# Delta rule in a small graph and mixture network: block solve with PSUM products, PE turns and alternating 64x64 products

### What is the reference?

```python
def step(S, x):
    qt, kt, vt, bt, gt = x
    S = S * jnp.exp(gt)[..., None, None]
    kv = jnp.einsum('bhk,ebhkv->ebhv', kt, S)
    delta = (vt[None] - kv) * bt[..., None]
    S = S + kt[None, :, :, :, None] * delta[..., None, :]
    ot = jnp.einsum('bhk,ebhkv->ebhv', qt * scale, S)
    return (S, ot)
...
gate = _silu((h @ Wg).reshape(Bs, Ls, H, DV))
core = core * jax.lax.rsqrt(jnp.mean(core * core, axis=-1, keepdims=True) + 1e-05)
core = core * o_norm_weight * gate
return core.reshape(Bs, Ls, VDIM) @ Wo
```

### Which lines change?

- The product of each substitution step and the turned matrix Ab now lie in PSUM, not in SBUF. ScalarE's two copies of Ab are gone. VectorE turns the first of the four 32x32 blocks itself, PE the other three.
- The 192 turns of the inverse on PE are gone. One VectorE transposition of 32x32 blocks writes Xf, and a ScalarE copy repeats one block of it.
- The zero-tile matmuls within the substitution and after the merges are gone.
- ScalarE clears those parts of XT that need it, in place of one GpSimd memset; it also makes dbeta. GpSimd no longer waits for the end of the substitution before it multiplies MT.
- The 64x64 products of chunks 0 and 1 (high) alternate with those of chunks 2 and 3 (low). The first solve stands ahead of the last two groups of high products.
- Key turns, gate projection and query products are put in another order and in other banks; VectorE scales the gate by its row before the merges end.

```diff
--- before
+++ after
@@ -86,7 +86,11 @@
 
         S = Sems()
 
-        bank = [ctx.enter_context(nc.psum_tensor(f"bank{i}", [P, 512], F32)) for i in range(8)]
+        bank = [ctx.enter_context(nc.psum_tensor(f"bank{i}", [P, 512], F32)) for i in range(4)]
+        wide = ctx.enter_context(nc.psum_tensor("wide", [P, B * B], F32))
+        bank += [wide[:, 0:512], wide[:, 512:1024]]
+        bank += [ctx.enter_context(nc.psum_tensor(f"bank{i}", [P, 512], F32)) for i in (6, 7)]
+        Ab = wide[:, :].rearrange("p (t s) -> p t s", t=B)
 
         ring = sb("ring", [P, SLOTS * UNIT])
...
@@ -188,9 +192,7 @@
         zrow = ring[:, 0:2 * UNIT].rearrange("p (h t) -> p h t", h=HEADS)
         AT = ring[:, 4 * UNIT:6 * UNIT].rearrange("p (n t) -> p n t", n=HC)
         MT = ring[:, 6 * UNIT:8 * UNIT].rearrange("p (h t) -> p h t", h=HEADS)
-        Ab = F_c[:, :].rearrange("p (t s) -> p t s", t=B)
         Xb = T_n[:, :].rearrange("p (t s) -> p t s", t=B)
-        prodb = F_b[:, 0:B * B // 4]
         T32 = F_b[:, :].rearrange("p (n s) -> p n s", n=HC)
         U = F_c[:, :].rearrange("p (two f) -> p two f", two=2)
...
@@ -358,11 +361,7 @@
                 g.wait_ge(S["kkb"], h + 1)
                 g.tensor_tensor(at_head(h), MT[:, h, :].rearrange("p (c t) -> p c t", c=PC),
                                 kkb[h % 2].rearrange("p (c t) -> p c t", c=PC), ALU.mult).then_inc(S["at_pool"], 1)
-            g.wait_ge(S["scan"], HEADS)
-            g.memset(XT[:, :, :], 0.0).then_inc(S["zeroed"], 1)
-
-
-            g.wait_ge(S["xrow"], B - 1)
+
             for h in range(HEADS):
                 g.wait_ge(S["qk"], h + 1)
...
@@ -479,19 +478,17 @@
                 for _ in range(n):
                     mm(bank[b][:, :], zer[:, 0:P], zer[:, :], start=True, stop=True)
 
-            def x64(c):
+            def low_product(c, h):
 
                 lo, hi = slice(0, 2 * B), slice(2 * B, P)
-                pe.wait_ge(S["t64"], c + 1)
-                pe.wait_ge(S["xt32"], 4)
-                if c >= 2:
-                    pe.wait_ge(S["xt64"], c - 1)
-                for h in range(HEADS):
-                    last = mm(bank[4 + c % 2][lo, h * DH:(h + 1) * DH], Xf[hi, c * HEADS + h, :],
-                              XT[hi, c * HEADS + h, hi], start=True, stop=True)
-                last.then_inc(S["x64_ps"], 1)
-
-
+                return mm(bank[(6, 7, 2, 3)[c]][hi, h * DH:(h + 1) * DH], AT[lo, c * HEADS + h, hi],
+                          Xf[lo, c * HEADS + h, :], start=True, stop=True)
+
+            def high_product(c, h):
+
+                lo, hi = slice(0, 2 * B), slice(2 * B, P)
+                return mm(bank[X64_BANKS[c]][lo, h * DH:(h + 1) * DH], Xf[hi, c * HEADS + h, :],
+                          XT[hi, c * HEADS + h, hi], start=True, stop=True)
 
             def open_bank(b):
...
+            pe.wait_ge(S["crow"], PAIR_HEADS)
             pe.wait_ge(S["at_pool"], POOLED)
             pe.wait_ge(S["at_dve"], HEADS - POOLED)
             for t in range(B):
-                for q in range(NB):
-                    r = slice(q * B, (q + 1) * B)
-                    last = mm(bank[6 + t // 16][r, (t % 16) * B:(t % 16 + 1) * B], AT[r, :, q * B + t], ident[r, r],
+                for q in range(1, NB):
+                    r = block_rows(q)
+                    last = mm(bank[4 + t // 16][r, (t % 16) * B:(t % 16 + 1) * B], AT[r, :, q * B + t], ident[r, r],
                               start=True, stop=True)
-                if t % 16 == 15:
-                    last.then_inc(S["ab_ps"], 1)
-            for c in range(PC):
-                for j in range(FC):
-                    last = tp(bank[(2, 3, 0, 1)[c]][:, j * P:(j + 1) * P], kp[:, j, 0, c * P:(c + 1) * P], ident[:, :])
-                last.then_inc(S["ktm_ps"], 1)
-
-            pe.wait_ge(S["ab"], 2)
-            proj_tm(fm(F_a), U_DG, bank[6], bank[7], "dg_ps")
+            last.then_inc(S["ab_ps"], 1)
+            pe.wait_ge(S["scan"], HEADS)
+            keys_tm(2)
+            keys_tm(3)
+
+            pe.wait_ge(S["at_dve"], HEADS - POOLED)
+            proj_chunk(fm(F_a), U_DG, bank[7], "dg_ps", 0)
+            pe.wait_ge(S["kd"], 3)
+            proj_chunk(fm(F_a), U_DG, bank[6], "dg_ps", 1)
             for j in range(PAIR_HEADS):
-                if j < 2:
-                    pe.wait_ge(S["kd"], 2 * j + 2)
-                else:
-                    pe.wait_ge(S["qk"], 2 * j - 2)
+                if j:
+                    pe.wait_ge(S["kd"], PC)
+                    pe.wait_ge(S["qk"], 2 * j - 1)
                 pair_products(j, 1, QK_BANKS, "qk_ps")
 
-            pe.wait_ge(S["zeroed"], 1)
             pe.wait_ge(S["crow"], PAIR_HEADS)
+            pe.wait_ge(S["qk"], HEADS)
             for t in range(B):
-                if t >= B // 2:
-                    if t == B // 2:
-                        pe.wait_ge(S["qk"], HEADS)
-                    keep_clock(0, 2 if t < 26 else 1)
                 if t:
                     pe.wait_ge(S["xrow"], t)
+                else:
+                    pe.wait_ge(S["zeroed"], 1)
                 for q in range(NB):
-                    r = slice(q * B, (q + 1) * B)
-                    last = mm(bank[4 + t // 16][r, (t % 16) * HC:(t % 16 + 1) * HC], Xb[r, t, :], ident[r, r],
+                    r = block_rows(q)
+                    last = mm(bank[2 + t // 16][r, (t % 16) * HC:(t % 16 + 1) * HC], Xb[r, t, :], ident[r, r],
                               start=True, stop=True)
                 if t % 16 == 15:
                     last.then_inc(S["xd_ps"], 1)
-            pe.wait_ge(S["silu"], 8)
-            pe.wait_ge(S["crow"], PAIR_HEADS)
-            for blocks, at in (((0, 2), 6), ((1,), 2)):
-                for s_ in range(B):
-                    for q in blocks:
-                        r = slice(q * B, (q + 1) * B)
-                        last = mm(bank[at + s_ // 16][r, (s_ % 16) * HC:(s_ % 16 + 1) * HC], Xb[r, :, s_], ident[r, r],
-                                  start=True, stop=True)
-                    if s_ % 16 == 15:
-                        last.then_inc(S["xf_ps"], 1)
-
-            pe.wait_ge(S["xf"], 4)
+            pe.wait_ge(S["at_pool"], POOLED)
+            pe.wait_ge(S["xf"], 1)
             G = HC // 2
             for g_ in range(2):
                 for n in range(G):
@@ -806,8 +800,8 @@
                         last = mm(bank[g_][ro, n * B:(n + 1) * B], AT[re, g_ * G + n, ro], Xf[re, g_ * G + n, 0:B],
                                   start=True, stop=True)
                 last.then_inc(S["t32_ps"], 1)
-            pe.wait_ge(S["xd"], 8)
-            pe.wait_ge(S["xf1"], 2)
+            pe.wait_ge(S["silu"], 8)
+            pe.wait_ge(S["xd"], 2 * NB)
             for g_ in range(2):
                 pe.wait_ge(S["t32_act"], g_ + 1)
...
@@ -820,19 +814,38 @@
                               start=True, stop=True)
                 last.then_inc(S["x32_ps"], 1)
 
-            lo, hi = slice(0, 2 * B), slice(2 * B, P)
-            for c in range(PC):
+            pe.wait_ge(S["xf"], 2)
+            for c in range(2):
                 pe.wait_ge(S["x21"], c // 2 + 1)
-                if c >= 2:
-                    pe.wait_ge(S["xt32"], 4)
                 for h in range(HEADS):
-                    last = mm(bank[(6, 7, 2, 3)[c]][hi, h * DH:(h + 1) * DH], AT[lo, c * HEADS + h, hi],
-                              Xf[lo, c * HEADS + h, :], start=True, stop=True)
+                    last = low_product(c, h)
                 last.then_inc(S["t64_ps"], 1)
-                if c:
-                    x64(c - 1)
-            x64(PC - 1)
-            keep_clock(2, 3)
+            pe.wait_ge(S["x21"], 2)
+            pe.wait_ge(S["xt32"], 4)
+            for c in range(2):
+                pe.wait_ge(S["t64"], c + 1)
+                for h in range(HEADS):
+                    low = low_product(c + 2, h)
+                    high = high_product(c, h)
+                low.then_inc(S["t64_ps"], 1)
+                high.then_inc(S["x64_ps"], 1)
+
+            def solve(c):
+
+                pe.wait_ge(S["xt64"], c + 1)
+                for h in range(HEADS):
+                    last = mm(bank[1][:, h * DH:(h + 1) * DH], XT[:, c * HEADS + h, :], vp[:, c, h * DH:(h + 1) * DH],
+                              start=True, stop=True)
+                last.then_inc(S["u_ps"], 1)
+
+            pe.wait_ge(S["xt0"], 1)
+            solve(0)
+            for c in range(2, PC):
+                pe.wait_ge(S["t64"], c + 1)
+                pe.wait_ge(S["xt64"], c - 1)
+                for h in range(HEADS):
+                    last = high_product(c, h)
+                last.then_inc(S["x64_ps"], 1)
 
             def own_outputs(c, hs):
...
@@ -1069,31 +1075,37 @@
                         A(kkb[h % 2], bank[KK_BANKS[h]][:, :], ACT.Copy).then_inc(S["kkb"], 1)
                 act.wait_ge(S["crow_ps"], j + 1)
                 A(crow(j), bank[4 + j % 2][:, :], ACT.Copy).then_inc(S["crow"], 1)
```

(86 more changed lines are left out.)

### What does the profiler show before the change?

How to read it: one execution, slowest core, us unless ns; L and a number is a source line. 1 busy time by engine, 2 the same in 40 slices (tenths; PEclk the granted TensorE clock), 3 DMA queues, 4 the chain that set the end, 5 groups by cost and what they waited for, 6 DMA issues and landing times.

```text
span 367.3 us, 6383 instructions
## 1 busy us (share of the span) xinstructions
PE 338.9 (92%) x2617; PEld 240.9 (66%) x2627; DVE 209.8 (57%) x546; ACT 113.5 (31%) x244; POOL 58.2 (16%) x76
## 2 busy tenths in 40 slices
PE   4599989899999999999999999989799999899995
PEld 3458686667778635769645446755654799898842
DVE  6656876587979563332134899248699642224241
ACT  5254463111101201122102445844496131111220
POOL 4500000000010000000003000846300794000000
PEclk9999999999999999999999899999999855579999
DMA  6996320333240303320000000000000000000001
GB/s 248 399 417 255 130 86 2 115 103 128 63 167 1 114 0 116 125 103 2 0 0 0 3 0 0 2 1 2 4 1 4 4 4 2 2 0 2 0 2 57
DMA packets 4159, 24.43 MB, mean 67 GB/s; under 512 B 857, under 2 KB 985, under 8 KB 1442
## 3 DMA queue, kind: packets, MB, share of 16 engines
q1 hardware_dynamic: 4130, 24.02, 17.5%
HBM read 23.50 MB, written 0.52 MB: 65 GB/s over the span
## 4 chain that ended last, share of the span: by engine, by line
PE 78%; DVE 13%; ACT 4%; issue 3%; DMA 1%; POOL 0%; SPq 0%; DVEq 0%; POOLq 0%; ACTq 0%
PE bank L423 20%; PE bank L437 9%; PE bank L509 7%; PE bank L480 3%; DVE T_n L1490 3%; DVE F_b L1488 3%; PE bank L872 3%; PE bank L560 2%; PE bank L606 2%; PE bank L795 2%; PE bank L634 2%; PE bank L637 2%; PE bank L829 2%; PE bank L490 2%; PE bank L840 2%
## 5 line engine op out<-in xcount | busy, mean ns | idle before, releaser
L423 PE MATMUL bank<-ring,F_a 128*128 128x512 f32 x160 | 73.6, 610 | 2.1 <-ACT F_a L932 1.8
L423 PEld LDWEIGHTS bank<-ring,F_a 128*128 128x128 f32 x160 | 30.3, 196 | 36.1 <-issue 33.3
L509 PE MATMUL bank<-split 128*128 128x256 f32 x168 | 28.6, 320 | 9.1 <-ACT split L941 4.9
L509 PEld LDWEIGHTS bank<-split 128*128 128x128 f32 x168 | 24.0, 209 | 13.2 <-DVE split L1232 8.2
L304 POOL TENSOR_TENSOR rstd<-mv,mhalf 128x1 f32<-128x1 f32 x12 | 6.6, 551 | 132.5 <-DVE mv L1144 132.2
L932 ACT ACTIVATE F_a<-bank 128x512 f32<-128x512 f32 x8 | 4.8, 597 | 57.6 <-PE bank L401 57.6
L437 PE MATMUL bank<-F_a,ring 128*128 128x256 f32 x96 | 21.5, 380 | 0.0
L480 PE MATMUL bank<-zer 128*128 128x512 bf16 x68 | 18.4, 388 | 2.4 <-issue 1.1
L437 PEld LDWEIGHTS bank<-F_a,ring 128*128 128x128 f32 x96 | 18.0, 190 | 2.8 <-issue 0.5
L941 ACT ACTIVATE split<-dst,ewl 128x256 fp32r<-128x256 bf16 x34 | 15.9, 500 | 1.0 <-DVE dst L1230 0.8
L509 PE MATMUL bank<-many 128*128 128x256 f32 x104 | 15.4, 296 | 0.0
(11 more groups left out here) (332 smaller groups left out, 649.3 us busy)
## 6 DMA issues: line engine op xcount, KB each, us to landing
ring<-in_weights SPq DMA_DIRECT2D x20, 1024.0 KB, 4.9
rows<-in_rows SPq DMA_DIRECT2D x1, 1548.0 KB, 13.5
xs<-in_x SPq DMA_DIRECT2D x1, 512.0 KB, 3.8
out<-xs SPq DMA_DIRECT2D x2, 256.0 KB, 2.0
gw<-in_gw SPq DMA_DIRECT2D x1, 184.0 KB, 13.5
ws<-in_ws SPq DMA_DIRECT2D x1, 128.0 KB
edge_i<-in_edges SPq DMA_DIRECT2D x1, 34.0 KB, 1.9
ew<-in_edge_weights SPq DMA_DIRECT2D x1, 34.0 KB, 1.9
```

The source lines that it names most:

```text
L423: last = mm(b[:, :], act[:, k, c * P:(c + 1) * P], wslot(u)[:, k, :], start=(k == 0), stop=(k == FC - 1))
L509: last = mm(bank[b][:, c * N:(c + 1) * N], held[:, 0, c * P:(c + 1) * P], held[:, 1 + part, :], start=False, stop=False, skip_group_check= ...
```

### What were the times without the change?

| What | Before |
|---|---|
| Median of 3 runs (lowest, highest) | 373.69 us (371.23, 373.89) |
| Profiled execution: time, span | 369.01 us, 367.3 us |
| Busy: PE, PE weight loads, VectorE, ScalarE, GpSimd | 338.9, 240.9, 209.8, 113.5, 58.2 us |
| Substitution steps on VectorE | 263.75 to 287.12 us of the span |
| Turning the inverse back, and merges, on PE | 288.43 to 315.24 us |
| First solve on PE | 316.64 to 319.96 us |
| PE's granted clock (1.00 is full), by stretch | 1.00 in 275 to 285 us, 0.82 in 285 to 295, 0.50 in 295 to 320, 0.72 in 320 to 330, 1.00 in 330 to 345 |

### What happened to the run time?

Run time went down by 4.4%.

The changed kernel takes 355.76 us (median of four executions, 354.77 to 356.25). The kernel before beside it takes 372.46 us (368.97 to 373.89). The ratio is 0.9561, with a 95% interval from 0.9485 to 0.9638: 16.7 us faster. The traced executions took 369.01 and 354.77 us, with spans of 367.3 and 353.0 us, so the traces explain 14.3 us of it.

The account below looks back on a forecast made before the run. One serial chain from the decay products to the first state update was taken to decide the time: 1.8 + 7 + 4.2 = 13 us, less about 1 us, 12 us off 373.7, so 361.8 us, range 357.5 to 367.5.

Parts of the forecast that it names:

- The clock in the merges: In the merges: PE's clock at 0.50; pairing half of 128 product instructions saves 3.1 us, three fillers 1.1 us.
- The turns of the inverse: After the last step: 6.93 us of turns and 1.3 us of filler delay go, transposition costs 1.3 us; net 7 us.
- The waits for ScalarE: New waits on ScalarE, which now also clears XT, cost about 1 us.
- The start: Before the substitution: with VectorE turning one block of four and no copy, VectorE starts it 1.8 us sooner.
- The substitution: The 31 steps keep their 23 us; a PSUM operand costs VectorE about the same as SBUF (416 and 424 ns).
- the rival: In the recursion, without fillers: lower clock lasts, solve 3.32 us not 2.00, end 376 us; chance 0.04 (slower by over 1%).
- The base: Whole kernel: the predicted 12 us are taken off 373.7 us.

### Why was the prediction right in direction and too small?

The prediction was 361.8 us, with a range from 357.5 to 367.5; the kernel takes 355.76 us. It gained 16.7 us by three parts that work together: the order of the 64x64 products, the turns of the inverse taken off PE, and GpSimd's work moved beside the substitution. The first does most on its own, 8.9 us when it is put into the kernel before with the early solve and without the three zero-tile matmuls behind the products. With the same products in groups the changed kernel takes 363.4 us in place of 355.5, mostly because PE's clock then stays at 0.50 until 319.2 us: 4.7 us of the loss lie behind the start of the first solve, where the instructions are the same.

**The clock in the merges: wrong, and the main reason.** The prediction took PE's lower level, 0.50, as given for the merges, and priced alternating products by overlap alone: 4.2 us with the three zero-tile matmuls (fillers) that go. That is the step that failed: it measured 8.7 us. The stretch from the run of 64x64 products to the first state update fell by 6.9 us, from 17.15 to 10.26, and what follows by another 1.8 us. The clock came back at 303.3 us, in the alternating products, and not at 325.5 us. The first solve then takes 1.95 us in place of 3.32, the last 32 product instructions 2.0 us. All eight traces of kernels with alternating products have the upper level back ahead of the first solve, wherever the solve stands; seven while the alternating products run, one 0.6 us after them. The three with products in groups (the kernel before, that kernel with the transposition alone, the changed kernel with its products in groups) have it 9 to 11 us after the solve's start. Being busy isn't enough: PE's rows fill 310 to 315 us of the kernel before, 5.00 of 5.00, at 0.50. Nor is taking turns between tiles: the 32x32 products just ahead do so at 0.50 from 294.3 to 297.9 us. What in the alternating 64x64 products brings the level back stays open. The Trainium skill, TensorE: Matmul & The Clock Gate, Part 1, says that the lower level is the default and that activity releases it; by busy time alone this trace doesn't agree.

**The turns of the inverse: right, a little too large.** Predicted were 7 us, with 1.3 us for the transposition. It took 1.99 us, and the stage gained 5.9 us. With that alone, the kernel before fell from 369.97 to 366.4 us. The waits for ScalarE, put at 1 us, came as forecast: PE waits 1.1 us for it ahead of the second 32x32 products, which start 1.4 us later after the first ones than before. But as much was won behind them, where PE in the kernel before waits 1.00 us after the first low product, so the merges took 8.33 us in place of 8.35.

**The start: wrong.** With one block of four turned by VectorE and no copy, 1.8 us were predicted; 0.6 came. Three blocks of turns on PE took as long as four (4.08 us against 4.07): at the upper level 119 turns took 2.48 us, 63 ns for three, where 255 took 3.87 us before, 61 ns for four. So one block less saved nothing. The clock fell to 0.50 at 262.3 us, which it didn't do before, but the last turns kept about the same pace. A gap of 1.20 us in PE's issue stayed. Only ScalarE's copy was saved.

**The substitution: right in its time, blind to what PSUM is for.** It took 23.45 us against 23.37, as predicted. But the prediction left out GpSimd. Its 20 us of products now start at 274.5 us, beside the substitution, and that is free only because each VectorE step has an operand in PSUM: with the product in SBUF the subtraction beside GpSimd takes 0.92 us in place of 0.42, and the kernel 364.11 us. With GpSimd's work left behind the substitution, the gate scaling runs into it: 6.24 us in place of 1.42, and 362.15 us in the traced execution that shows it. In another execution of that kernel it took 2.8 us, and the kernel 355.84. Without that part, transposition and product order put into the kernel before gave 6.3 us together, less than the 8.9 us of the order alone: there the scaling took 8.48 us.

**The dropped fillers: the rival didn't happen.** Without the zero-tile matmuls in PE's pauses, it had the lower clock last through the recursion and the kernel end at 376 us. The clock did fall sooner, at 286.2 us in place of 291.4, but it came back sooner still.

**The base.** The 12 us were taken off the median of 373.7 us, while the rows came from an execution of 369.01 us. From that one the same sum gives 357 us. Of the miss of 6.0 us, 2.3 us are the terms above (14.3 measured, 12 predicted): 4.5 us more from the products and what follows them and 1.0 us more because the waits for ScalarE were made up for, less 1.1 us for the turns, 1.2 us for the start and 0.9 us lost where nothing was predicted. The other 3.7 us are the distance of median and traced execution, 4.7 us before and 1.0 us after. Where the longer executions of the kernel before lose their time stays open.

### What carries over to other kernels?

Price PE work at the level the clock will have after the change, and look at what PE did just before each rise: the order of the same small products moved 7 to 8 us here. Before moving GpSimd's work beside VectorE, see which VectorE instructions have both inputs in SBUF, and give one input to PSUM or move the work. Parts tested alone don't add up when one brings another's work into a collision, so test them together as well.

### What did the runs show of the hardware?

- A VectorE instruction with two SBUF inputs slows beside GpSimd's two-input products: 255 elements went from 0.42 to 0.92 us, and a 512-element one from 0.69 us to as much as 5.48. GpSimd pays less, 1.41 us against 1.26. With one VectorE input in PSUM neither slowed. The Trainium skill, GPSIMD Engine Reference, section Specifications, says that GpSimd's SBUF interfaces are shared with VectorE and that VectorE instructions with two SBUF inputs contend; the traces agree, and add that the loss varies between executions of one kernel (2.8 and 6.2 us for the same two instructions).
- PE's clock can stay at 0.50 for 34 us (291.4 to 325.5) with PE busy for most of them, on 32x32 and 64x64 products and then on the first solve. In the changed kernel it rose at 303.3 us, in the 64x64 products of two kinds that alternate (from 301.1 us on); with the same products in groups of one kind it rose only at 319.2 us, 11 us behind the start of the solve.
- A VectorE transposition in 32x32 blocks of 1,024 elements a partition takes 1.99 us on 128 partitions and 1.90 us on 32, more than the 1.4 us of two copies of 512 elements (0.69 us each).
